# Projection turns spread over the batches, and five groups' output products moved from the expert layers into the last batch's attention

## The diff under test

The turns of the causal layers are assigned anew: the projections for cycles 2, 3, 10 and 11 begin with two turns at the end of the batch before (X and Q0 of the first half), and the rest keeps empty turns between. The plain layer's last output products (Y) in cycle 8 move to other turns, and the row statistics come two head groups earlier. In the last batch of each causal layer five turns hold output products of expert groups 0 to 4 instead of one of group 0, with their residuals and mean squares; ScalarE takes one root of all five at once. The expert part makes these only for groups 5 to 7. In those two batches (cycles 3 and 11) GpSimd masks steps 0, 3, 5, 9 and 11 of each head group instead of 0, 3 and 11, and VectorE masks step 7 ahead of the drain of turn 1 in all causal batches.

```diff
-POOL_MASKS = (0, 3, 11)
+def pool_masks(r):
+    return (0, 3, 5, 9, 11) if r // HGS in (B - 1, CYCLES - 1) else (0, 3, 11)
...
-IN_MASKED_ROUNDS = (("X", 0), ("Q0", 0), ("Q1", 0), ("V", 0), ("X", 1), ("Q0", 1), ("Q1", 1), ("QT", 0), None, ("KT", 0),
-                    ("QT", 1), ("KT", 1), ("V", 1))
+WHOLE = {(0, 0): "X0", (0, 1): "Q00", (0, 2): "Q10", (0, 3): "V0", (1, 0): "X1", (1, 1): "Q01", (1, 2): "Q11", (1, 3): "QT0",
+         (2, 1): "KT0", (2, 2): "QT1", (2, 3): "KT1", (3, 0): "V1"}
+BEGUN = {(0, 0): "Q10", (0, 1): "V0", (0, 2): "X1", (1, 0): "Q01", (1, 1): "Q11", (1, 3): "QT0", (2, 1): "KT0", (2, 2): "QT1",
+         (2, 3): "KT1", (3, 0): "V1"}
+def begins_ahead(k):
+    return k in (2, 3, 2 * B + 2, 2 * B + 3)
+W_TURNS = ((0, 2), (1, 0), (1, 2), (2, 0), (2, 1))
+NW = len(W_TURNS)
+OUTPUT_TURNS = ((0, 0), (0, 1), *W_TURNS[:NW - 2])
...
-            fills = {divmod(n, 4): (what[0], k, what[1]) for n, what in enumerate(IN_MASKED_ROUNDS) if what}
+            fills = {turn: (what[:-1], k, int(what[-1])) for turn, what in (BEGUN if begins_ahead(k) else WHOLE).items()}
+            if begins_ahead(k + 1):
+                at = ((3, 2), (3, 3)) if cycle == 2 * B else ((3, 1), (3, 2))
+                fills |= {at[0]: ("X", k + 1, 0), at[1]: ("Q0", k + 1, 0)}
...
-        fills |= {(3, 2): ("Y", cycle - 1, 0), (3, 3): ("Y", cycle - 1, 1)}
+        at = ((2, 0), (3, 1)) if cycle == 2 * B else ((3, 2), (3, 3))
+        fills |= {at[a]: ("Y", cycle - 1, a) for a in range(2)}
     if cycle in (B - 1, CYCLES - 1):
-        fills |= {(2, 0): ("W", cycle, 0), (3, 0): ("XS", cycle, 0), (3, 1): ("R", cycle, 0)}
+        fills |= {turn: ("W", cycle, g) for g, turn in enumerate(W_TURNS)}
+        fills |= {(3, 1): ("XS", cycle, 0), (3, 2): ("R", cycle, 0)}
...
# TensorE, expert part
-                    if not last:
+                    if NW <= g + 1 < NG:
                         y_product(g + 1, (g + 1) % 2)
...
# ScalarE, attention of the last batch and expert part
-                        if cycle in (B - 1, CYCLES - 1) and hg == HGS - 2 and n == 6:
-                            root_log(("x", cycle, 0), fn["msx"][:, :], G)
+                        if cycle in (B - 1, CYCLES - 1) and hg == HGS - 2 and n == 9:
+                            root_log(*rows_of_groups(cycle, 0, NW))
...
-                    if not last:
-                        load(LOG_EXP)
-                        if k == B - 1 and g in (4, 5):
-                            root(*half_root(B, g - 4))
-                        root(("x", k, g + 1), fn["msx"][:, :], G)
+                    if k == B - 1 and g in (4, 5):
+                        load(LOG_EXP)
+                        root(*half_root(B, g - 4))
+                    if NW <= g + 1 < NG:
+                        load(LOG_EXP)
+                        root(*rows_of_groups(k, g + 1, g + 2))
...
# VectorE, attention and expert part
+                if what and what[0] == "W":
+                    mean_squares(what[1], what[2], fill_index[what])
...
-                        if n and not (causal and n in (2, 3)):
+                        if n and not (causal and n in (2, 3, 7)):
                             mask(r, n)
+                        if causal and turn == 1:
+                            mask(r, 7)
...
-                    if not last:
-                        dve.wait_ge(f["ao_ready"], g + 1)
+                    if NW <= g + 1 < NG:
+                        dve.wait_ge(f["ao_ready"], g + 2 - NW)
                         residual(k, g + 1, PS[:, 7, :], None)
+                        mean_squares(k, g + 1, None)
...
# GpSimd
-                        mask(r, 11)
+                        for n in pool_masks(r)[2:]:
+                            mask(r, n)
```

More of the change, by code:

```diff
@@ L144, in make_plan @@
                     if diagonal:
-                        masked = plan.masked_by_pool if n in POOL_MASKS else plan.masked
+                        masked = plan.masked_by_pool if n in pool_masks(r) else plan.masked
                         masked[r, n] = len(masked)
@@ L301, in build @@
         hid["d3"] = cut(pool_pr, 14).rearrange("p (k t) -> p k t", k=1)
-        fn = {n: sb(n, [P, G]) for n in ("redx", "msx", "rx")}
+        redx = sb("redx", [P, G])
+        msx, rx = (sb(n, [P, NG * G]) for n in ("msx", "rx"))
         rt = {n: sb(n, [P, G, E]) for n in ("lg", "lm", "ex", "pr", "wins", "selw")}
@@ L502, in fill @@
                 elif kind == "W":
-                    pe.wait_ge(ffn_sems[k]["yT_ready"], 1)
+                    pe.wait_ge(ffn_sems[k]["yT_ready"], a + 1)
                     for j in range(G):
-                        ins = nc.tensor.matmul(bank[:, j * OUTC:(j + 1) * OUTC], yT[:, 0, j * P:(j + 1) * P],
+                        ins = nc.tensor.matmul(bank[:, j * OUTC:(j + 1) * OUTC], yT[:, a % 2, j * P:(j + 1) * P],
                                                wffn("wo", 0, MASKED), start=True, stop=True)
@@ L789, in half_root, with rows_of_groups @@
                 return ("half", k, a), var8[:, :], P
+            def rows_of_groups(k, first, end):
+                return ("x", k, first), msx[:, G * first:G * end], G * (end - first)
             def roots_at(cycle, r, n):
@@ L799, in roots_at @@
                 if k < CYCLES and k not in (B, B + 1) and r == 3:
-                    if n == (4 if causal else 1):
+                    if n == 1 and not causal:
                         return rows_root(k)
+                if k < CYCLES and k not in (B, B + 1) and r == 1 and n == 4 and causal:
+                    return rows_root(k)
                 return None
@@ L823, in attend @@
                             root_exp(what[2])
-                        if cycle in (B - 1, CYCLES - 1) and hg == HGS - 2 and n == 6:
-                            root_log(("x", cycle, 0), fn["msx"][:, :], G)
-                        if cycle in (B - 1, CYCLES - 1) and hg == HGS - 2 and n == 7:
-                            root_exp(G)
-                        if cycle in (B - 1, CYCLES - 1) and hg == HGS - 1 and n == 10:
+                        if cycle in (B - 1, CYCLES - 1) and hg == HGS - 2 and n == 9:
+                            root_log(*rows_of_groups(cycle, 0, NW))
+                        if cycle in (B - 1, CYCLES - 1) and hg == HGS - 2 and n == 10:
+                            root_exp(NW * G)
+                        if cycle in (B - 1, CYCLES - 1) and hg == HGS - 1 and n == 11:
                             act.wait_ge(ffn_sems[cycle]["lm_ready"], 1)
@@ L1113, in drain @@
                 elif kind == "W":
-                    residual(k, 0, bank, n)
+                    residual(k, a, bank, n)
                 elif kind == "XS":
@@ L1207, in residual, with mean_squares @@
                                 tiles[:, :, MASKED:C], ALU.add).then_inc(f["x1_ready"] if n is None else s["t_free"], 1)
+            def mean_squares(k, g, n):
+                f = ffn_sems[k]
+                tiles = h0_all[:, G * g:G * (g + 1), :]
                 if n is None:
-                    dve.wait_ge(f["x1_ready"], g)
+                    dve.wait_ge(f["x1_ready"], g - NW + 1)
                 else:
@@ L1213, in residual @@
                 dve.wait_ge(f["sqx_done"], g + 1)
-                step(v.tensor_reduce(fn["redx"][:, :], sqx, AX.X, ALU.add))
+                step(v.tensor_reduce(redx[:, :], sqx, AX.X, ALU.add))
                 settle()
-                v.tensor_scalar(fn["msx"][:, :], fn["redx"][:, :], 1.0 / C, FFN_EPS, ALU.mult, ALU.add).then_inc(s["v_ready"], 1)
+                ins = v.tensor_scalar(msx[:, G * g:G * (g + 1)], redx[:, :], 1.0 / C, FFN_EPS, ALU.mult, ALU.add)
+                if g < NW - 1:
+                    step(ins)
+                else:
+                    settle()
+                    ins.then_inc(s["v_ready"], 1)
             def normed(k, g):
                 f = ffn_sems[k]
-                better_root(("x", k, g), fn["msx"][:, :], G, fn["rx"][:, :])
+                if g == 0 or g >= NW:
+                    some = slice(0, G * NW) if g == 0 else slice(G * g, G * (g + 1))
+                    better_root(("x", k, g), msx[:, some], some.stop - some.start, rx[:, some])
                 if g == 1:
@@ L1224, in normed @@
                     dve.wait_ge(f["xtr_ready"], g - 1)
-                v.tensor_tensor(xs, h0_all[:, G * g:G * (g + 1), :], fn["rx"][:, :].unsqueeze(2).broadcast_to([P, G, C]),
+                v.tensor_tensor(xs, h0_all[:, G * g:G * (g + 1), :], rx[:, G * g:G * (g + 1)].unsqueeze(2).broadcast_to([P, G, C]),
                                 ALU.mult).then_inc(f["xs_ready"], 1)
@@ L1314, in work_after @@
                 if projects:
-                    if (r, turn) == (0, 2):
+                    if (r, turn) == ((0, 0) if causal and begins_ahead(k) else (0, 2)):
                         normalise(k, 1)
@@ L1320, in work_after @@
                     maxima(k)
[L1321 to L1324, removed]
```

(18 more changed lines are left out.)

## The computation

```python
def ffn(x, ...):                       # layers "f0" and "f1"
    h = rms(x, n1_w)
    q, k = rms(heads(h @ wq.T), qn_w), rms(heads(h @ wk.T), kn_w)    # 16 heads of 8
    attn = softmax(causal(q @ k.T * 8 ** -0.5))
    ao = (attn @ v) @ wo.T;  ao[:, :, :32] = 0
    x = x + ao
    xf = rms(x, n2_w)
    wts = top2 of softmax(xf @ gate_w.T), renormalised
    moe = sum over e of wts[:, e] * expert_e(xf);  moe[:, :, :32] = 0
    return x + moe
x = x + 0.5 * ffn(layernorm(x))
x = x + attention(layernorm(x))        # layer "at": rms, rope, not causal
x = x + 0.5 * ffn(layernorm(x))
```

## The kernel as it stood

| what | value |
|---|---|
| time, median of 3 | 1521.61 us (1521.01 to 1521.83) |
| the profiled execution's own time | 1520.78 us |
| its span in the trace | 1519.1 us |
| TensorE (PE) busy | 1436.0 us, 95% |
| ScalarE (ACT) busy | 1270.0 us, 84% |
| VectorE (DVE) busy | 756.3 us, 50% |
| GpSimd (POOL) busy | 323.1 us, 21% |
| exponentials of the attention, L811 ACT, x1152 | 1019.8 us |
| masks on VectorE, L1197 and L1194, x170 | 118.7 us |
| masks on GpSimd, L1646, x106 | 63.2 us |
| table loads of ScalarE, L762, x78 | 100.1 us |

### One profiled run, no edit

How to read it: one execution, slowest core, us unless ns; L and a number is a source line. 1 busy time by engine, 2 the same in 40 slices (tenths; PEclk the granted TensorE clock), 3 DMA queues, 4 the chain that set the end, 5 groups by cost and what they waited for, 6 DMA issues and landing times.

```text
span 1519.1 us, 27267 instructions
## 1 busy us (share of the span) xinstructions
PE 1436.0 (95%) x10368; PEld 541.1 (36%) x10368; DVE 756.3 (50%) x2014; ACT 1270.0 (84%) x1584; POOL 323.1 (21%) x471
## 2 busy tenths in 40 slices
PE   3899999999999999999999999999999999999999
PEld 3222222236666532212222222223222322365656
DVE  6565665445667622422432442346766654454543
ACT  2899999985555579999999999999999999856564
POOL 3334342100021303301401420114343421000000
PEclk8899999999999999999999999999999999999999
DMA  5442524100000211221230231132414232000000
GB/s 182 125 134 59 148 51 134 49 1 1 0 1 22 74 40 44 69 72 25 67 93 25 67 93 25 46 100 54 144 50 134 71 114 49 1 11 12 8 14 14
DMA packets 67774, 92.10 MB, mean 61 GB/s; under 512 B 6320, under 2 KB 43440, under 8 KB 67504
## 3 DMA queue, kind: packets, MB, share of 16 engines
q1 hardware_dynamic: 67140, 89.59, 20.4%
q10 hardware_dynamic: 492, 0.66, 0.2%
HBM read 48.55 MB, written 41.68 MB: 59 GB/s over the span
## 4 chain that ended last, share of the span: by engine, by line
PE 32%; ACT 19%; issue 13%; DVE 2%; ACTq 0%; POOL 0%; POOLq 0%; DVEq 0%
ACT probs L811 19%; PE PS L653 10%; PE PS L572 7%; PE PS L595 5%; PE PS L665 5%; PE PS L482 2%; PE PS L487 1%; PE PS L500 1%; PE PS L622 0%; PE PS L637 0%; PE PS L496 0%; DVE QS L1104 0%; DVE rest L1106 0%; ACT guess L778 0%; PE PS L477 0%
## 5 line engine op out<-in xcount | busy, mean ns | idle before, releaser
L811 ACT ACTIVATE probs<-PS 128x1024 f32<-128x1024 f32 (+2 forms) x1152 | 1019.8, 1077 | 37.7 <-PE PS L595 29.6
L572 PE MATMUL PS<-probs,V 128*9 128x512 f32 (+3 forms) x5120 | 588.0, 531 | 16.5 <-DVE oT L1161 6.2
L595 PE MATMUL PS<-EQ,EK 64*128 64x512 bf16 (+3 forms) x2560 | 391.6, 352 | 42.6 <-ACT probs L811 12.4
L595 PEld LDWEIGHTS PS<-EQ,EK 64*128 64x128 bf16 x2560 | 101.0, 93 | 540.3 <-ACT probs L811 486.0
L850 ACT ACTIVATE probs<-PS 128x512 f32<-128x512 f32 x208 | 122.0, 597 | 138.2 <-PE PS L653 137.8
L1161 DVE STREAM_TRANSPOSE oT<-PS 128x512 f32<-128x512 f32 x96 | 68.7, 716 | 269.3 <-PE PS L572 269.0
L653 PE MATMUL PS<-probs,w_ffn 128*128 128x512 f32 x320 | 145.6, 594 | 0.0
L572 PEld LDWEIGHTS PS<-probs,V 128*9 128x9 f32 x5120 | 76.8, 88 | 184.1 <-issue 139.5
L653 PE MATMUL PS<-QS,w_ffn 128*128 128x512 f32 x288 | 135.3, 596 | 0.0
L1646 POOL TENSOR_SCALAR_AFFINE_SELECT probs<-probs 128x512 f32<-128x512 f32 (+1 forms) x106 | 63.2, 600 | 301.6 <-ACT probs L811 301.6
L1577 POOL TENSOR_TENSOR turn_a<-nq 128x256 f32<-128x256 f32 x88 | 55.6, 661 | 327.2 <-DVE nq L1085 326.5
(11 more groups left out here) (153 smaller groups left out, 980.7 us busy)
## 6 DMA issues: line engine op xcount, KB each, us to landing
EQ<-q_rows SPq DMA_DIRECT2D x96, 224.0 KB
EK<-k_rows SPq DMA_DIRECT2D x94, 224.0 KB
q_rows<-QS SPq DMA_DIRECT2D x22, 384.0 KB, 2.9
k_rows<-QS SPq DMA_DIRECT2D x22, 384.0 KB, 3.0
q_rows<-QS SPq DMA_DIRECT2D x22, 256.0 KB, 2.3
k_rows<-QS SPq DMA_DIRECT2D x22, 256.0 KB, 2.3
q_rows<-QS SPq DMA_DIRECT2D x22, 128.0 KB, 1.8
k_rows<-QS SPq DMA_DIRECT2D x22, 128.0 KB, 1.8
```

Source lines behind the costliest of these rows:

```text
L572: ins = nc.tensor.matmul(O_sums[BLOCK * h:BLOCK * h + D + 1, off:GW], V[:, k % 2, i, HH * (r % HGS) + h, :], probs[:, slot, col:col + GW - ...
L595: ins = nc.tensor.matmul(PS[:, unit.bank + j, col:col + w], EK[rows_of, r % 2, pair, i * P:(i + 1) * P], EQ[rows_of, r % 2, pair, c * GW + ...
L811: nc.scalar.activation(probs[:, unit.slot:unit.slot + unit.banks, 0:unit.width], PS[:, unit.bank:unit.bank + unit.banks, 0:unit.width], AC ...
```

## A guess before measuring

It took TensorE to bound the expert groups and ScalarE's exponentials to pace causal attention while no turn is filled. 1521.6 - 6.9 + 2.2 - 2 gave about 1515 us, range 1509 to 1520.

## On the chip

The kernel needs nearly the same time, 0.22% more.

The changed kernel is slower: 1525.59 us (median of 15 runs, 1523.91 to 1526.63) against 1522.06 us (1521.01 to 1523.12). The ratio is 1.0022, 95% interval 1.0015 to 1.0029, so about 3.3 us. The spans of the two profiled executions, 1523.2 and 1519.1 us as rounded, differ by 4.2 us.

The account below looks back on a forecast made before the run.

Parts of the forecast that it names:

- The spacing of the turns: Causal attention: better spaced projection turns shorten ScalarE's 9.1 us wait for scores, taken as 2 us less for both layers.
- The other side: First and last batches: extra turns and VectorE's longer queue stall TensorE's buffers, then ScalarE; about 1525 us; slower given 0.08.
- The expert parts: Expert layers: four output products fewer in each, 0.86 us apiece in the chain of waits, 6.9 us less.
- The last batches: Last batches' attention: the output products moved there add about 1.1 us per layer, 2.2 us for both.
- the price of one product: Last batches' attention: a head group with one output product takes 16.84 us, 0.13 more than one without.
- slack: Causal head group: TensorE busy 15.36 of 16.71 us leaves 1.35; two products need 1.72, estimated at 0.5 us.
- its busy time: Causal attention: VectorE gets four more residuals and mean squares, but was busy only 5.72 of 16.71 us.

## Review

### Why the prediction was wrong

The prediction was 1515 us, faster; measured are 1525.6 us, slower. Its sum had three terms: 6.9 us less in the expert parts, 2.2 us more in the last batches, and 2 us less from better spaced projection turns. Between the two traces they came out at -4.8, +5.3 and +2.6 us, so the moved turns missed by 4.6 us, the last batches by 3.1 and the expert parts by 2.1.

**The main cause, which the prediction did not have at all.** The change also moves the row root, the root for the layernorm rows of the batch two ahead, into head group 1 of the batches, behind the root of half a batch's q and k norms that was already there. ScalarE's guess for it goes to a buffer that VectorE had not yet read, and ScalarE stood still for 1.54 us, in four batches of the execution (two in each causal layer). With that root alone put off by two steps, and VectorE's use of it by one turn, the kernel took 1519.5 us, 6.1 less than the changed kernel and 2.4 less than the one before; with only VectorE's use put off, the wait stayed and so did those head groups' times. The prediction put the move's price at nothing: it said of VectorE and GpSimd that they get empty turns, and did not ask which buffer the moved root shares with its new neighbour. That ScalarE's exponentials set the pace there was in its own argument, and so a wait of ScalarE is paid nearly in full: the four head groups fell by 1.2 to 1.5 us each when it went, 5.4 in all.

This wait is why the kernel became slower, and it is half of the miss. Without it the kernel gains 2.4 us, not the 6.6 that were forecast; nearly all of the rest is in the two terms of the output products below.

**The spacing of the turns: right in kind and near in size.** It was said to give 2 us through shorter waits of ScalarE for scores. With the wait for the buffer gone, the first three batches of both causal layers together took 430.8 us against 433.6 before, 2.9 less. The second batch of each layer, with twelve filled turns before and after, took 0.6 us less, and in f1 ScalarE's waits for scores in it fell from 4.2 to 2.9 us. The third took 1.1 less, with two turns fewer, and the first, with two more, 0.4 and 0.2 us more. The mask of step 7 moved as well and was not tried by itself, so its share in this is not known.

**The other side.** The prediction's strongest case against itself came to about 1525 us, near the measured time, and that is mostly luck. It had 1 us for each of the eight moved products, where the last batches grew by 5.3 us in all, and 3 us for crowded turns in each layer's first batch. Those two batches did grow by 3.0 us in the changed kernel, but all except 0.6 us of that went with the wait for the buffer. What it had right is the longer queue of VectorE in the last batches, 0.67 us in each.

**The expert parts: mechanism right, size too large.** Each output product taken out was to save its 0.86 us in the chain. A group fell by 0.60 us, from 25.68 to 25.08, and the two parts by 4.8 us, not 6.9. The reason, as the two traces read, is a wait that the product had covered; no run took the table load away to try it. The timeline of the changed kernel:

```profile
1350.70 0.60 ACT L877 ACTIVATE probs<-PS 128x512 f32<-128x512 f32 x1 [1.12 <-PE PS L675]
...
1351.31 1.28 ACT L784 ACT_TABLE_LOAD   x1
...
1352.61 1.08 ACT L877 ACTIVATE probs<-PS 128x512 f32<-128x512 f32 x2
1353.25 0.30 PEld L675 LDWEIGHTS PS<-QS,w_ffn 128*128 128x128 f32 x2 [0.85 <-ACT probs L877]
```

Before the Silu, ScalarE loads its table for 1.28 us. TensorE needs the PSUM bank that the Silu empties, and gets its next matrix in at 1353.25. In the kernel before, the product's weights stood between those two pieces of work, and the next matrix came in behind them without idle time:

```profile
1346.21 0.86 PEld L622 LDWEIGHTS PS<-w_ffn,yT 128*128 128x128 f32 x7 [0.24 <-issue]
1346.99 0.30 PEld L653 LDWEIGHTS PS<-QS,w_ffn 128*128 128x128 f32 x2
```

After the change TensorE loses about 0.26 us there (an estimate, 0.86 less 0.60). The table load that remains became part of the path; the one that the change removed, after the Silu, was not on it. The Trainium skill, "ScalarE: Activation LUTs", section "What ACT_TABLE_LOAD costs", gives about 1283 ns for the load, and the trace agrees with 1.28 us; it adds a drain of about 1380 ns to each switch, and there the trace differs: the Silu starts at 1352.61, 0.02 us after the load's end, and the load starts 0.01 us after the activation ahead of it, so the measured cost is the load alone.

**The last batches: mis-sized, for two reasons.** Their cost was put at 1.1 us each (its own prices, 0.13 and twice 0.5 less the 0.13 already there, make 1.0); they grew by 2.64. First, the price of one product was read from a window that straddled two head groups: 0.13 us. Cut at the head groups' first exponentials, the head group with one product and its root took 17.45 against 16.71 us in the kernel before, 0.74 more, and after the change head group 0, with one product and no root, took 0.60 more. The "slack" of 1.35 us of TensorE is an average over a head group: with a ring of three pairs of banks TensorE works at most three score units ahead, so a piece put in at one place can cost ScalarE time there even if TensorE is idle elsewhere. Second, VectorE was judged by its busy time, 5.7 of 16.7 us, when what counts is what stands ahead of an urgent instruction in its queue. With the mean squares and the next turned output behind turn 1 instead of ahead of the transposition of the sums, head group 1 of the last batch took 17.73 us instead of 18.40. The two masks moved to GpSimd did not help; with them back on VectorE that head group took 18.16 us.

**The sum.** Expert parts -4.8, last batches +5.3, moved turns with the wait +2.6, the plain layer +0.3 and scatter of the start +0.8 make the +4.2 us between the two traces. By timed runs of the halves, the kernel with the moved turns alone took 2.45 us more than the one before, and the kernel with the moved products alone 0.53 (an interval that includes zero).

Open is the 0.3 us of the plain layer. It is in head group 0 of its first batch, which took 30.05 us against 29.70, stood in each kernel that had the new wait of ScalarE and not in the two changed ones without it; nothing here shows how they hang together. The 1.0 us that two products cost in head group 1 with VectorE out of the way is put down to TensorE's time and its short lead by argument, not by a run.

### What to carry to other kernels

When a step moves to another place in an in-order queue, list the single buffers and the signals that it shares with its new neighbours: here a root whose steps take 0.2 us each cost up to 1.5 us because the one before it had not been consumed. Cut windows at the work's own landmarks (the first exponential of a head group), never at round lengths, before a price is read from them; and read slack at the place where the work is put in, not as an average over the stage. Where an engine is busy all of the time, a piece taken out may have been the cover of another engine's latency, so a group saves less than the piece's own time.

### What the runs showed of the hardware

The first step of refining a root on VectorE, a product of two inputs in SBUF, took 0.13 to 0.18 us for 128x16 in the six places of the changed kernel where GpSimd was idle, and 0.58 us in the two places, cycles 1 and 9, where GpSimd was in the midst of four multiplications. For 128x128 with GpSimd idle it took 0.25 us. The lines of the changed kernel's timelines of VectorE and GpSimd in cycle 9:

```profile
1132.82 1.07 DVE L1225 TENSOR_TENSOR probs<-probs,seen 128x512 f32<-128x512 f32 x1 [1.12 <-ACT probs L838]
1133.81 0.58 DVE L991 TENSOR_TENSOR better<-guess 128x16 f32<-128x16 f32 x1
1134.43 0.54 DVE L993 SCALAR_TENSOR_TENSOR better<-better,ve 128x16 f32<-128x16 f32 x1
```

```profile
1132.73 2.77 POOL L1624 TENSOR_TENSOR turn_a<-nq 128x256 f32<-128x256 f32 x4
```

The mask at 1132.82, of a kind that took 0.65 and 0.69 us elsewhere in this head group, took 1.07 there. The Trainium skill, "SBUF — State Buffer", section "Who interferes with whom", says that a VectorE instruction with two SBUF inputs and a GpSimd instruction that reads SBUF contend; these durations agree with it. This contention is not what made the kernel slower: in cycles 0 and 8 the same refinement ran beside an idle GpSimd and ScalarE's wait was 1.53 and 1.54 us all the same, and the head groups' times did not move when VectorE's use of the root alone was put off.
